# The rear of an eight-core kernel: eight stages of one 128-token tile in two streams, in place of four stages of two tiles

### Which function is being tuned?

```python
x = x + _L0_attn_ref(_layernorm(x), ...)      # local attention of 16 heads of 8, pooled attention, gate
x = x + _L0_ffn_ref(_layernorm(x), ...)       # 8 experts of 352, top 2
x = x + _L1_attn_ref(_layernorm(x), ...)      # state space of 64 states
x = x + _L1_ffn_ref(_layernorm(x), ...)       # below; this is where the change acts

def _layer(x, wqkv, qs, ksc, wo, lg, lb, w1, b1, w2, b2):     # twice (DEPTH = 2)
    h = shift_token(x)                        # second half of the features from the token before
    q, k, v = jnp.split(h @ wqkv, 3, axis=-1) # 8 heads of 64
    q = l2norm(q) * qs
    k = l2norm(k) * ksc
    q, k = rotary_xpos(q, k)
    o = local_attention(q, k, v)              # windows of 64 queries look at 128 keys
    x = x + o @ wo
    h = shift_token(x)
    h = (h - mu) / jnp.sqrt(var + 1e-05) * lg + lb
    a, g = jnp.split(h @ w1 + b1, 2, axis=-1) # 341 each
    return x + (a * jax.nn.gelu(g)) @ w2 + b2
```

### What does the change do?

The rear has eight stages g: layer g // 4, tile g % 4, with two units, two windows and a feed-forward of one tile each. They run in two streams, stages 0, 1, 4, 5, 6 in one and 2, 3, 7 in the other. Each stream has four PSUM banks and its own rotation rooms, squares, probabilities, transposed probabilities, feed-forward buffers and semaphores. The steps of the inverse norm have places of their own instead of lying between the rotations of a unit. For the stages in AHEAD the units come before the w1 matmuls of the stage before in the stream. The output leaves tile by tile. All step numbers and lags are new, those of the front too, whose operations stay the same.

```diff
-UNITS = 4
-WH = 4
+UNITS = 2
+WH = 2
...
-        qr = sb("qr", [P, UNITS, S])
+        first_rope = [sb(f"first_rope{i}", [P, S])[:] for i in range(4)]
+        rope_a = [first_rope[0:2], [gate_w[:, i * S:(i + 1) * S] for i in range(2)]]
+        rope_b = [first_rope[2:4], [gate_w[:, (2 + i) * S:(3 + i) * S] for i in range(2)]]
+        squares = [[room[:, NP + i] for i in range(2)], [up_w[:, i * S:(i + 1) * S] for i in range(2)]]
+        qr = sb("qr", [P, 2 * UNITS, S])
        ...
-        ptw = room[:, NP + 2:NP + 4].rearrange("p w (n q) -> p w n q", n=NP)
-        ot = [loc_t.rearrange("p t q -> p (t q)").rearrange("p (n q) -> p n q", n=NP),
-              down_w[:, 0:NP * TT].rearrange("p (n t) d -> p n (t d)", n=NP)]
-        gel = gate_w[:, 0:3 * TH].rearrange("p (c q) -> p c q", c=3)
-        mlp = up_w[:, 2 * S:2 * S + 3 * TH].rearrange("p (c q) -> p c q", c=3)
-        spare = up_w[:, 2 * S + 3 * TH:2 * S + 5 * TH]
-        hn, xn_rear = spare[:, 0:TH], spare[:, TH:2 * TH].rearrange("p (t d) -> p t d", t=2)
-        y_mid, y_bias = (down_w[:, NP * TT + i * NT:NP * TT + (i + 1) * NT, :] for i in range(2))
-        wmax = sb("wmax", [P, 4, 3 * NP])
+        ptw = [room[:, NP + 2:NP + 4].rearrange("p w (n q) -> p w n q", n=NP),
+               down_w[:, 8:16].rearrange("p (w n) q -> p w n q", w=2)]
+        ot = [loc_t.rearrange("p t (n q) -> p t n q", n=NP), down_w[:, 0:8].rearrange("p (t n) q -> p t n q", t=2)]
+        ff_room = [rings[:, 2].rearrange("p a h q -> p (a h q)"), up_w[:, 2 * S:4 * S]]
+        gel, mlp = ([r[:, i * 3 * P:(i + 1) * 3 * P].rearrange("p (c q) -> p c q", c=3) for r in ff_room] for i in range(2))
+        hn, xn_rear = ([r[:, (6 + i) * P:(7 + i) * P] for r in ff_room] for i in range(2))
+        y_mid, y_bias = (b.rearrange("p t n d -> p (t n d)")[:, 0:S].rearrange("p (t d) -> p t d", t=NT) for b in (v0, v0_step))
...
+        STREAMS = [[0, 1, 4, 5, 6], [2, 3, 7]]
+        AHEAD = [1, 3, 4, 5, 6]
+        d = [{n: sem(f"{n}_{a}") for n in PER_STAGE} for a in "ab"]
...
         UNIT_AT = [
-            [4450, 4457, 4505, 4535],
-            [6580, 6615, 6631, 6671],
-            [6785, 6822, 6857, 6888],
-            [7947, 8108, 8198, 8250],
+            [7587, 7645],
+            [8542, 8544],
+            [8725, 8733],
+            [9092, 9116],
+            [8958, 8974],
+            [9369, 9414],
+            [10185, 10231],
+            [10273, 10298],
+        ]
...
         WINDOW_AT = [
-            [4899, 4971, 5037, 5091],
-            [6765, 6800, 6832, 6885],
-            [7088, 7120, 7217, 7262],
-            [10257, 10444, 10698, 10911],
+            [8332, 8346],
+            [8747, 8756],
+            [8952, 8956],
+            [9504, 9532],
+            [9066, 9077],
+            [9853, 9865],
+            [10470, 10532],
+            [10578, 10628],
         ]
-        FF_AT = [6117, 7263, 8146, 13287]
+        FF_AT = [8600, 8942, 9116, 9787, 9414, 10219, 10918, 11152]
...
+        def score_bank(g, i):
+            return (4, 0)[stream(g)] + i
+        def turned_bank(g):
+            return (4, 0)[stream(g)] + 2
+        def out_bank(g):
+            return (4, 0)[stream(g)] + 3
...
+        def gate_part(g, c):
+            return ps[0:H_CHUNKS[c][1], score_bank(g, 0), c * P:(c + 1) * P]
+        def value_part(g, c):
+            return ps[0:H_CHUNKS[c][1], out_bank(g), c * P:(c + 1) * P]
+        def moved_part(g):
+            return ps[:, out_bank(g), P:P + W]
...
+            def ff_columns(g):
+                l = g // 4
+                if g == 0:
                     wait_loaded(act, "rear")
-                act.wait_ge(d["f_made"], j + 1)
-                A.activation(hn, ps[:, out_bank(j), 0:TH], ACT.Identity, scale=ln_g[l][:],
-                             bias=ln_b[l][:]).then_inc(d["f_cols"], 1)
-                A.activation(table_of[:, 2 * j + 1:2 * j + 2], eps4[:, 0:1], ACT.Gelu)
-            def gelu(j, c):
+                wait_stage(act, g, "f_made", 1)
+                A.activation(hn[stream(g)], ps[:, out_bank(g), 2 * P:3 * P], ACT.Identity, scale=ln_g[l][:],
+                             bias=ln_b[l][:]).then_inc(done(g, "f_cols"), 1)
+                A.activation(table_of[:, 2 * g + 1:2 * g + 2], eps4[:, 0:1], ACT.Gelu)
+            def gelu(g, c):
                 n = H_CHUNKS[c][1]
-                act.wait_ge(d["ga"], at(j, "ga", 2 if c == 2 else 1))
-                if j:
-                    act.wait_ge(d["mlp"], at(j - 1, "mlp", 3))
-                A.activation(gel[0:n, c, :], gate_part(j, c), ACT.Gelu,
-                             bias=b1g[j // 2][0:n, c:c + 1]).then_inc(d["gelu"], 1)
+                wait_stage(act, g, "ga", 1)
+                A.activation(gel[stream(g)][0:n, c, :], gate_part(g, c), ACT.Gelu,
+                             bias=b1g[g // 4][0:n, c:c + 1]).then_inc(done(g, "gelu"), 1)
...
+            def scores(g, i):
+                l, t = divmod(g, 4)
+                w = 2 * t + i
                 if i == 0:
-                    pe.wait_ge(d["qt_ready"], at(j, "qt_ready", UNITS))
+                    wait_stage(pe, g, "qt_ready", UNITS)
+                    if t:
+                        wait_stage(pe, g - 1, "qt_ready", UNITS)
+                    if g in AHEAD:
+                        wait_stage(pe, last_of_stream(g), "gelu", 3)
...
+                    wait_stage(pe, g, "f_cols", 1)
+                    if next_of_stream(g) in AHEAD:
+                        wait_stage(pe, next_of_stream(g), "parts", 1)
+                    else:
+                        wait_stage(pe, g, "probs", 1)
+                    for c, (lo, n) in enumerate(H_CHUNKS):
+                        last = T.matmul(gate_part(g, c), w1[l][:, HID + lo:HID + lo + n], hn[stream(g)], start=True, stop=True)
+                    last.then_inc(done(g, "ga"), 1)
+                    for c, (lo, n) in enumerate(H_CHUNKS):
+                        last = T.matmul(value_part(g, c), w1[l][:, lo:lo + n], hn[stream(g)], start=True, stop=True)
+                    last.then_inc(done(g, "ga"), 1)
+                for _ in once(s, FF_AT[g], (147, 223, 281, 159, 210, 121, 329, 365)[g]):
+                    wait_stage(pe, g, "mlp", 3)
+                    for c, (lo, n) in enumerate(H_CHUNKS):
+                        last = T.matmul(ps[:, out_bank(g), 3 * P:4 * P], mlp[stream(g)][0:n, c, :],
+                                        w2[l][0:n, c, :], start=(c == 0), stop=(c == 2))
+                    last.then_inc(done(g, "w2"), 1)
...
+                for u in placed(s, UNIT_AT[g], (-92, -79, 12, -20, -90, -23, -251, -211)[g]):
+                    wait_stage(pe, g, "h_ready", 1)
+                    if t:
+                        wait_stage(pe, g - 1, "h_ready", 1)
+                    if g == 0 and u == 1:
                         pe.wait_ge(m_shifted, NH)
-                    if u >= 2:
-                        pe.wait_ge(d["parts"], at(j, "parts", u - 1))
-                    t = 2 * h + u % 2
-                    T.matmul(ps[:, score_bank(j, u), :], ht[:, t * P:(t + 1) * P], wqkv[l][:, u // 2, :],
-                             start=True, stop=True).then_inc(d["qk_made"], 1)
+                    wait_stage(pe, last_of_stream(g), "probs", u + 1)
+                    if u == 0 and g not in AHEAD:
+                        wait_stage(pe, last_of_stream(g), "gelu", 3)
+                    T.matmul(ps[:, score_bank(g, u), :], ht[:, t * P:(t + 1) * P], wqkv[l][:, u, :],
+                             start=True, stop=True).then_inc(done(g, "qk_made"), 1)
...
+            def parts(g, u):
+                l, t = divmod(g, 4)
+                a = stream(g)
+                src = ps[:, score_bank(g, u), :]
+                if g == 0 and u == 0:
                     dve.wait_ge(rope_ready, 4)
-                c_part, s_part = rope_a[u % 2][:], rope_b[u % 2][:]
-                dve.wait_ge(d["sq"], at(j, "sq", u + 1))
-                if UNITS * j + u >= 2:
-                    dve.wait_ge(d["rot"], at(j, "rot", u - 1))
-                if u == 2:
-                    dve.wait_ge(d["parts"], at(j, "parts", 2))
-                V.tensor_tensor(h8(c_part), h8(src), rope_c[l][i][:, t, :].unsqueeze(1)
+                c_part, s_part = rope_a[a][u], rope_b[a][u]
+                wait_stage(dve, g, "sq", u + 1)
+                wait_stage(dve, last_of_stream(g), "rot", u + 1)
+                V.tensor_tensor(h8(c_part), h8(src), rope_c[l][u][:, t, :].unsqueeze(1)
                                 .to_broadcast([P, 8, W]), ALU.mult)
-                for a, c in ((0, 32), (32, 0)):
-                    if u >= 2:
-                        for k in range(2):
-                            inverse_norm_step(0, 6 * (u - 2) + 3 * (a // 32) + k)
-                    V.tensor_tensor(h8(s_part)[:, :, a:a + 32], h8(src)[:, :, c:c + 32],
-                                    rope_s[l][i][:, t, a:a + 32].unsqueeze(1).to_broadcast([P, 8, 32]), ALU.mult)
-                    if u >= 2:
```

(155 more changed lines are left out.)

668 lines of the change are left out of this document (277 added, 391 removed), and 8 rows, old and new, of the table CHUNK_AT.

### Where does the old version spend its time?

The page is one execution under the profiler, slowest core; times in us unless marked ns, Lnnn a source line. Parts: engine busy times, 40 slices in busy tenths (PEclk is TensorE's granted clock), DMA queues, the critical chain, the costliest instruction groups (busy, mean ns, idle before and its releaser), DMA issues. The chain is left out here.

```text
span 329.5 us, 5178 instructions; the slowest of 8 cores (325.2 to 329.5 us)
## 1 busy us (share of the span) xinstructions
PE 267.4 (81%) x1685; PEld 193.1 (59%) x1685; DVE 202.5 (61%) x599; ACT 154.4 (47%) x437; POOL 150.4 (46%) x241
## 2 busy tenths in 40 slices
PE   6859699999999998999969776857668897466744
PEld 2324476677678886897747664323457772255633
DVE  2766734556746566756897542699985539943222
ACT  1613536455444534446525814525385845436322
POOL 2896675653453579764652441231351605303120
PEclk9989755555779999999998996997999999859968
DMA  5369963000000000000100000201000000200000
GB/s 121 67 210 337 340 185 36 0 0 2 0 2 1 3 0 1 2 0 0 35 0 1 2 0 2 62 2 33 0 3 0 2 3 0 65 0 17 2 0 16
DMA packets 10699, 12.79 MB, mean 39 GB/s; under 512 B 4464, under 2 KB 8624, under 8 KB 10288
## 3 DMA queue, kind: packets, MB, share of 16 engines
q1 hardware_dynamic: 10672, 12.47, 13.7%
HBM read 10.63 MB, written 0.26 MB: 33 GB/s over the span
## 5 line engine op out<-in xcount | busy, mean ns | idle before, releaser
L589 POOL TENSOR_TENSOR low<-low,wqk 128x256 f32<-128x256 f32 (+1 forms) x48 | 35.1, 739 | 30.7 <-PE ps L1036 15.3
L618 POOL TENSOR_TENSOR qr<-rope_a,rope_b 128x512 f32<-128x512 f32 x16 | 20.5, 1280 | 38.3 <-DVE ss L1707 38.3
L735 ACT ACTIVATE low<-ps 128x256 f32<-128x256 f32 (+1 forms) x48 | 18.3, 382 | 33.7 <-PE ps L1024 21.7
L625 POOL TENSOR_TENSOR rings<-rings,wmax 128x512 f32<-128x512 f32 x16 | 16.9, 1053 | 36.3 <-DVE wmax L1740 36.1
L1519 DVE SCALAR_TENSOR_TENSOR low<-low,ps 128x256 f32<-128x256 f32 (+1 forms) x48 | 20.0, 418 | 21.8 <-ACT wqk L736 21.4
L507 POOL TENSOR_TENSOR rings<-rings,key_before 128x512 f32<-128x512 f32 x16 | 20.3, 1270 | 28.2 <-ACT rings L700 28.0
L1023 PE MATMUL ps<-xt,gate_w 128*128 128x256 f32 (+1 forms) x96 | 31.2, 408 | 1.7 <-DVE low L1519 1.7
L1036 PEld LDWEIGHTS ps<-down_w,low 128*128 128x128 f32 (+1 forms) x192 | 26.7, 191 | 9.0 <-POOL low L589 5.3
L1036 PE MATMUL ps<-down_w,low 128*128 128x128 f32 (+1 forms) x192 | 28.5, 279 | 3.5 <-POOL low L589 3.2
L1024 PE MATMUL ps<-xt,up_w 128*128 128x256 f32 (+1 forms) x96 | 30.2, 398 | 0.0
L827 ACT ACTIVATE rings<-ps,wmax 128x128 f32<-128x128 f32 x64 | 22.7, 379 | 11.2 <-DVE wmax L1733 11.2
(11 more groups left out here) (256 smaller groups left out, 619.3 us busy)
## 6 DMA issues: line engine op xcount, KB each, us to landing
down_w<-in_down_w SPq DMA_DIRECT2D x1, 1536.0 KB, 17.6
wqkv<-in_wqkv SPq DMA_DIRECT2D x2, 768.0 KB, 15.4
vte<-vt SPq DMA_DIRECT2D x12, 128.0 KB, 2.3
gate_w<-in_gate_w SPq DMA_DIRECT2D x1, 1408.0 KB, 13.5
up_w<-in_up_w SPq DMA_DIRECT2D x1, 1408.0 KB, 17.1
w<-in_w SPq DMA_DIRECT2D x2, 341.0 KB, 9.6
wqk<-in_wqk SPq DMA_DIRECT2D x1, 512.0 KB, 4.7
wo<-in_wo SPq DMA_DIRECT2D x2, 256.0 KB, 15.0
```

The costliest lines, as they stand in the source:

```text
L589: G.tensor_tensor(hid[0:n, k % 2, :], sil[0:n, k % 2, :], up[0:n, k % 2, :], ALU.mult).then_inc(m_hid, 1)
L618: G.tensor_tensor(qr[:, u, :], rope_a[u % 2][:], rope_b[u % 2][:], ALU.add).then_inc(d["rot"], 1)
L735: A.activation(sil[0:n, k % 2, :], ps[0:n, k % 2, 0:TH], ACT.Tanh, scale=0.5)
```

### How long did it take before?

| What | Value |
|---|---|
| time, median of 2 runs | 331.6 us (330.23 to 332.96) |
| the profiled execution, its own time | 331.63 us |
| span of its slowest core (all cores) | 329.5 us (325.2 to 329.5) |
| TensorE matmul busy | 267.4 us, 81% of the span |
| VectorE busy | 202.5 us, 61% |
| ScalarE busy | 154.4 us, 47% |
| GpSimd busy | 150.4 us, 46% |

### What happened to the run time?

Slower: a run takes 0.72% more time than it did.

The changed kernel takes 333.43 us (median of 43 executions) against 330.86 us (42): a ratio of 1.0072, 95% interval 1.0053 to 1.0091. It is slightly but clearly slower, outside the range of 307 to 332 us.

What follows compares the result with a forecast made beforehand. The prediction took the rear's unfilled last stage, a chain of short steps handing over between engines, as the place to gain. 14 us less and 4 us more gave 10 to 11 us less: 320.5 us, between 307 and 332.

Steps and rivals of the forecast that it cites:

- Loads: ScalarE table loads in the rear: 8 more, 10 us of ScalarE, which has room; perhaps 2 us on the chain.
- The last feed-forward: End of the last stage: 16 us becomes about 11 us for one tile, started some 2 us after its neighbour's; 3 us less.
- The projections and windows ahead of it: Last stage before its feed-forward, 42 us: 6 us less, as the second tile no longer waits for the first one's banks.
- The fuller middle: Rear before the last stage: filled better with two chains having their own PSUM banks and buffers; 5 us less.
- The feed-forward matmuls: Rear: each 256-column matmul (471 ns) becomes two of 128 columns (278 ns each), 85 ns more a pair; 2 to 3 us more.
- The way to the other side: In-order queues: late semaphores hold up the other stream too; 337 us with table loads on the path; slower by over 2%: 0.16.

### Why was the prediction wrong?

The forecast was 320.5 us, 10 to 11 us less than before; the kernel became 0.72% slower (interval 0.53% to 0.91%), 2.4 us. The main cause of the slowdown that the runs show is ScalarE's function tables. Halving the stages doubled the feed-forwards, and each switches from Exp to Gelu and back: 18 loads of 1.28 us in the rear instead of 8. With all of them taken out (Tanh for Gelu) the changed kernel is 0.66% faster than the kernel before (0.33% to 0.99%); the same cut in the kernel before gives 0.35% (0.04% slower to 0.75% faster); and eight more loads in the kernel before, nothing else than these and the small activations that ask for them, cost 1.63% (1.19% to 2.08%).

The loads explain why the kernel is slower, but not most of the distance to the forecast. Without loads in either kernel the change would be worth about 0.3%, or 1 us, not clear of noise, where the forecast had 14 us of gains. So two things went wrong: the price of the loads, 3.4 us for the 2 us forecast, and the gains they were set against, which make up most of the 13 us between forecast and result.

- **Loads.** The forecast counted 8 more, 10 us of ScalarE with "perhaps 2 us" on the chain. They are 10 more, 12.8 us. All loads together cost the changed kernel 4.6 us and the kernel before 1.2 us, so 3.4 us of the difference are theirs, give or take 2 (an estimate from the intervals of the ratios). The forecast said that ScalarE "has room", and over the whole span it does, at 47% busy; but from 242 to 270 us it was busy 19.8 of 28 us before the change, and 22.2 after. The two profiled kernels without loads bear this out: with 27.3 us of TensorE's half clock after the experts the changed one takes 148.2 or 148.3 us from there to the last y and the kernel before 147.6 us, while with their loads they take 152.0 to 152.2 us and 148.2 or 148.3 us with 34.1 us of it each. The Trainium skill, "ScalarE: Activation LUTs", section "Rules for kernel authors", advises to group by table set and do all of one set before switching. By that rule the new order, in which Exp of one stream and Gelu of the other alternate, pays, and the trace agrees: it has 18 loads where 16 were placed by hand, because once a window's Exps took the table that the other stream's Gelus needed.
- **The last feed-forward**, 16 us for two tiles, was forecast at 11 us for one, two such side by side, 3 us less. This is nearly right: it takes 10.1 us from its first matmul at 317.4 us, its neighbour's begins 4.0 us before it and ends 1.1 us before it, and the pair takes 14.1 us where the two tiles took 16.2.
- **The projections and windows ahead of it**, 42 us, were forecast 6 us shorter. From the start of the last stage to the last feed-forward's first matmul there are 31.9 us where there were 42.5, but the new last stage is one tile, and the other tile of the pair has begun before it. So this is no saving by itself, and none reached the end. From the start of the last stage to the last y the time fell by 16.6 us on the slowest cores (58.3 to 41.7).
- **The fuller middle**, forecast 5 us shorter, is the step that failed. The last stage starts at 284.6 us instead of 265.4 (medians of the cores), 19 us later, and takes back the whole gain of the tail. Part of it is only work done earlier, as one more tile's feed-forward and the last stages' first matmuls lie ahead of that point. But the old kernel had two streams too, with four banks each, and every stage carried two tiles; the new one has two streams of one tile. The tiles of a pair no longer travel together: in layer 1 the second tile's y comes at 239.6 instead of 212.9 us and at 284.3 instead of 264.8. The forecast called it a gain that two chains have their own banks, which they had before. TensorE was busy 76% of the middle in both kernels (70.2 of 92.5 us at a granted clock of 0.94, 83.2 of 109.5 us at 0.88), so it was no fuller.
- **The feed-forward matmuls** in halves were forecast 2 to 3 us dearer. 85 ns for each of the 48 pairs would be 4 us; the trace has 18.0 us before and 18.8 us after (93 of the 96 are recorded), so the term was too large, and no part of the loss.
- **The way to the other side**, late semaphores that hold up the other stream through the in-order queues, at 337 us with all table loads on the path, had the loads right as a cause, but put the path at 6 us more where the whole change came to 2.4 us more. That late semaphores in the queues cost time is not shown: with stage 3's feed-forward put ahead of stage 5's windows its result came 4.6 us earlier and the end not at all (ratio 1.0093, interval 1.0034 to 1.0152).
- **TensorE's clock** was left out. In the profiled execution six of eight cores had 34.1 to 37.6 us of half clock (1.2 of 2.4 GHz) after the experts and took 152.0 to 153.1 us from there to the last y; the two with 20.5 us took 147.5 and 147.7. But the kernel before took 147.4 to 147.7 us with 27.3 us of half clock, and 148.2 and 148.3 us with 34.1. So at the same clock the changed rear is 3.8 us longer, and the clock is not the main cause. Over many executions the spread of the cores grew as well. As the metric is the slowest core, the wider spread (standard deviation 3.3 us, 1.7 before) gives 1.0 us of the 1.9 us by which the average slowest span grew.

What stays open: which hand-overs hold the middle back once the loads are gone. A chain through the norm's Newton steps is ruled out (with 1.25 us less in each of five stages, the three later starts that were compared stayed within 0.1 us; ratio 1.0031, interval 0.9981 to 1.0080). That fewer tiles in flight is what costs, was read from the two traces and not tried: it takes an order in which stage 1 travels with stage 0. All queue orders were new at once, the front's too; in the profiled executions the front ended 1.2 us earlier, so it isn't where the time went.

### What carries over to other kernels?

Before a stage is halved, count what it pays per stage and not per element, table switches first, and price them in the stretch where that engine is busiest, not by its share of the span. Ask how many tiles are in flight before and after: two streams of one tile are half of two streams of two (that this costs time was not tried here). A shorter tail is a gain only if its start does not move by as much, so follow the time at which each tile's result is ready, both tiles of a pair.

### What did the hardware show?

- A table load takes 1283 ns, and ScalarE's next instruction starts 20 ns behind it (254.47 us, 1.28 us; the next at 255.77 us). The Trainium skill, "ScalarE: Activation LUTs", section "What ACT_TABLE_LOAD costs", has the same 1283 ns. It adds a drain of 1380 ns to each switch; in these traces there is none, as the instruction ahead of that load ended 0.01 us before it.
- Cores that run the same program in the same execution fall into two groups by clock. In the 31 executions of the changed kernel, 110 of 248 core spans lie from 320 to 328 us and 138 from 328 to 334 us, with only 24 of them from 326 to 328. In the profiled execution core 5 had 13.6 us more of half clock in the rear than core 4 (34.1 and 20.5 us) and took 4.6 us longer. The first result behind a stretch that only core 5 was granted at half clock (209.5 to 217 us) came 1.0 us later than on core 4.
- A VectorE step of 0.17 us can take 1.05 us when it begins beside a GpSimd operation on SBUF, and ends with it. Of the 84 small steps of the norm from 180 us on (core 5 of the changed kernel), 13 began beside one; 7 of these took 0.47 to 1.13 us, the others 0.14 to 0.18:

```profile
207.34 1.04 POOL L660 TENSOR_TENSOR rings<-rings,wmax 128x512 f32<-128x512 f32 x1 [2.22 <-DVE wmax L1763]
207.35 1.05 DVE L1713 TENSOR_SCALAR nw<-nw 128x16 int32<-128x16 int32 x1
209.02 1.04 POOL L660 TENSOR_TENSOR rings<-rings,wmax 128x512 f32<-128x512 f32 x1 [0.64 <-DVE wmax L1763]
209.03 1.05 DVE L1720 SCALAR_TENSOR_TENSOR nw<-nw 128x16 f32<-128x16 f32 x1
```

VectorE's busy time therefore holds some waiting for GpSimd.
